# One gathered column of 28 moved from GpSimd to SyncE, and the types' loads to ScalarE's queue

**Trace summary.** How to read it: one execution, slowest core, us unless ns; L and a number is a source line. 1 busy time by engine, 2 the same in 40 slices (tenths; PEclk the granted TensorE clock), 3 DMA queues, 4 the chain that set the end, 5 groups by cost and what they waited for, 6 DMA issues and landing times. The chain is left out here.

```text
span 4521.1 us, 38487 instructions
## 1 busy us (share of the span) xinstructions
PE 2324.7 (51%) x9656; PEld 1490.7 (33%) x9656; DVE 2949.6 (65%) x3905; ACT 955.9 (21%) x1485; POOL 3342.9 (74%) x3131
## 2 busy tenths in 40 slices
PE   6740167766777730000433332067884667666663
PEld 6730044444555520000433332022321444444441
DVE  9986477776888846666311111068885789889884
ACT  0002122212555421111000000045552111111110
POOL 7777777774777747777588888877773777777776
PEclk9975555555899965555555555588997777778776
DMA  1024444442444432222122222255552111111110
GB/s 31 14 69 153 104 95 101 100 97 70 160 157 169 149 100 68 70 68 68 15 6 6 6 6 6 5 150 183 173 180 83 29 28 29 31 30 29 31 29 9
DMA packets 353503, 328.32 MB, mean 73 GB/s; under 512 B 228075, under 2 KB 300342, under 8 KB 352076
## 3 DMA queue, kind: packets, MB, share of 16 engines
q1 hardware_dynamic: 84640, 230.35, 14.3%
q0 software_dynamic: 143616, 45.45, 10.6%
q10 hardware_dynamic: 125024, 50.06, 4.9%
HBM read 170.38 MB, written 156.58 MB: 72 GB/s over the span
## 5 line engine op out<-in xcount | busy, mean ns | idle before, releaser
L549 POOL DMA_INDIRECT ring<-x_table,pos x784 | 777.0, 991 | 351.2 <-issue 243.2
L1489 POOL DMA_INDIRECT sum_table<-e_add_rows,e_add_idx x392 | 613.5, 1565 | 119.6 <-issue 116.3
L2074 PE MATMUL g_pX<-w,g_h_T 128*128 128x512 f32 x784 | 436.2, 707 | 169.0 <-DVEq L1931 169.0
L549 POOL DMA_INDIRECT ring<-h_table,src x392 | 406.1, 1036 | 129.2 <-issue 123.2
L549 POOL DMA_INDIRECT ring<-g_table,pos x392 | 378.3, 965 | 165.0 <-issue 124.4
L1895 POOL DMA_INDIRECT out_x<-g_out_rows,end_index x392 | 408.1, 1041 | 119.5 <-issue 119.5
L549 POOL DMA_INDIRECT ring<-con_table,pos x372 | 381.9, 1027 | 144.7 <-issue 112.8
L348 POOL DMA_INDIRECT x_dst<-in_x,dst x392 | 374.2, 955 | 132.0 <-issue 132.0
L1795 PE MATMUL f_pH<-f_T,w2in 128*128 128x448 f32 x672 | 310.7, 603 | 217.6 <-DVE f_T L1662 217.6
L1544 PE MATMUL e_pS<-e_values,e_equal 128*128 128x18 f32 x784 | 168.8, 378 | 386.6 <-DVEq L1518 320.5
L168 ACT ACTIVATE norm_sq<-norm_xc 128x896 f32<-128x896 f32 x168 | 157.2, 949 | 848.1 <-DVE norm_xc L141 663.9
(11 more groups left out here) (347 smaller groups left out, 5039.3 us busy)
## 6 DMA issues: line engine op xcount, KB each, us to landing
f_sums<-sum_table ACTq DMA_DIRECT2D x126, 238.0 KB
sum_table<-c_zero SPq DMA_DIRECT2D x39, 715.0 KB
rows_near<-con_table SPq DMA_DIRECT2D x1536, 0.1 KB
g_table<-c_g SPq DMA_DIRECT2D x42, 448.0 KB, 2.5
rows_near<-con_table ACTq DMA_DIRECT2D x1024, 0.1 KB
h_table<-a_xp SPq DMA_DIRECT2D x28, 560.0 KB, 3.4
a_x<-in_x SPq DMA_DIRECT2D x28, 448.0 KB, 6.0
b_h_node<-h_table ACTq DMA_DIRECT2D x28, 448.0 KB, 5.0
```

Source lines behind the costliest of these rows:

```text
L549: pool.indirect_dma_start(out=ring[:, t, :], out_offset=None, in_=table, in_offset=bass.IndirectOffsetOnAxis(ap=idx[:, c * C + t:c * C + t ...
L1489: pool.indirect_dma_start(out=g.sums[b], out_offset=bass.IndirectOffsetOnAxis(ap=aidx[:, c % 2, t:t + 1], axis=0), in_=add[:, c % 2, t, :] ...
L2074: last = nc.tensor.matmul(pX[d % 2][:, j * 512:(j + 1) * 512], tsb[:, 0, quad], g.w3[:, (2 * d + j) % 4, :], start=True, stop=True)
```

**Starting point.**

| | us |
|---|---|
| median of 3 runs (4511.86 to 4518.66) | 4512.85 |
| time of the profiled execution | 4522.77 |
| its span | 4521.1 |
| GpSimd busy | 3342.9 (74%) |
| VectorE busy | 2949.6 (65%) |
| TensorE matmul busy | 2324.7 (51%) |
| ScalarE busy | 955.9 (21%) |

**Computes.**

```python
h = jnp.maximum(_layernorm(x, axis=-1), 0.0)
# relations layer, with h, src, dst and the edges' types (86 relations, 16 bases)
x_ = h[src]; y = h[dst]
c = w_comp[etype]
xb = jnp.einsum('ei,bio->ebo', x_, weight)
msg = jnp.einsum('eb,ebo->eo', c, xb)
x_hat = x_ @ A1_w.T + A1_b
y_hat = y @ A2_w.T + A2_b + rel_emb[etype]
a = jnp.tanh(jax.nn.relu(jnp.sum(x_hat * y_hat, axis=-1) / scale))
nei = jax.ops.segment_sum(a[:, None] * msg, dst, num_segments=N)
curr = h[src[last_e]] @ self_loop_weight
h_new = jnp.where((in_deg > 0)[:, None], nei + curr, 0)
x = x + jax.nn.relu(h_new)
```

**Change tried.** SyncE now fetches the last of the 28 columns of chunks 2 to 13, row by row, straight into the ring. VectorE computes the row starts once, ahead of its first chunk, and waits for these rows beside the gathers. GpSimd gathers 27 columns of these chunks. The types' loads are issued by ScalarE between its copies.

```diff
         @block.sync
         def _(sp):
             g.sem.clear_before(sp)
-            for c in range(EC):
-                for i, to in enumerate(parts):
-                    if c:
-                        sp.wait_ge(rel_done, (c - 1) * Q + (QE, Q)[i])
-                    sp.dma_start(etype[:, to], g.etype_rows[c * CE + to.start:c * CE + to.stop].partition_broadcast(NREL)
-                                 ).then_inc(type_here[i], 16)
+            sp.wait_ge(starts_ready, 1)
+            for c in range(2, EC):
+                sp.wait_ge(ring_free, c - 1)
+                fetch_rows(nc, sp, mybir.EngineType.SP, g.T3, starts[:, c:c + 1], ring[:, c % 2, C - 1:C, :], last_here[c % 2])
...
-                gather_rows(pool, g.T3, ring[:, c % 2], g.posI, c, rows[c % 2])
+                gather_rows(pool, g.T3, ring[:, c % 2], g.posI, c, rows[c % 2], hi=C - 1 if c > 1 else C)
...
-                dve.wait_ge(rows[c % 2], GAT * (c // 2 + 1))
+                dve.wait_ge(rows[c % 2], GAT * (c // 2 + 1) - 16 * (c // 2))
+                if c > 1:
+                    dve.wait_ge(last_here[c % 2], 16 * P * (c // 2))
...
+            nc.vector.tensor_scalar(starts[:], g.posF[:, C - 1:ET:C], float(4 * F), None, ALU.mult)
+            dve.drain().then_inc(starts_ready, 1)
...
+            def load_types(c, i):
+                to = parts[i]
+                act.dma_start(etype[:, to], g.etype_rows[c * CE + to.start:c * CE + to.stop].partition_broadcast(NREL)
+                              ).then_inc(type_here[i], 16)
+
+            load_types(0, 0)
+            load_types(0, 1)
...
                 quad(c, (4,))
                 if more:
+                    load_types(c + 1, 0)
...
                 quad(c, (6,))
                 if more:
+                    load_types(c + 1, 1)
```

More of the change, by code:

```diff
@@ L1877, in stage_relations @@
         D = C // 2
+        starts, starts_ready = sb("row_starts", [P, EC], i32), S("starts_ready")
+        last_here = [S("last_here0"), S("last_here1")]
         @block.sync
```

**Effect.** Slower: a run takes 11.9% more time than it did.

| | before | after |
|---|---|---|
| median of 5 runs, us | 4518.14 | 5055.55 |
| span of the profiled execution, us | 4521.1 | 5044.9 |

The ratio is 1.1187 (95% interval 1.1175 to 1.1199): the change makes the kernel 537 us slower. The five runs of the kernel before include the three whose median of 4512.85 us is given above.

The account below looks back on a forecast made before the run. GpSimd was taken to bound the kernel before, SyncE's fetches after: from 3516 us, 12 x 125 = 1505 us to 5021 us, then 95, 36 and 12 us, a span near 5165 us; predicted 5150 us, range 4660 to 5240 us.

Parts of the forecast that it names:

- SyncE becomes the chain that sets the end, from the first centring on, without a stop.: Fetch on SyncE: starts at about 3516 us, when the first chunk is centred, and runs without a stop to 5021 us.
- the ring allows no lead: Relations stage: VectorE, centring a chunk every 66 us, waits for each fetched column; SyncE cannot run ahead in the ring.
- A row costs 0.98 us, a column 125 us, twelve 1505 us.: SyncE's fetch: load, move, transfer about 0.82 us plus gaps, 0.98 us a row; 128 rows 125 us; 12 columns 1505 us.
- A load's time goes by loads and not by values.: SyncE's register load: one value was taken to cost the 0.562 us that a load for four rows had taken.
- The rival: SyncE's load goes by values: tens of ns, column 64 us, about 4507 us; at 140 ns 4570 us. Within 0.2%: chance 0.04.
- The old tail follows behind the last column: 95 us to the last output rows, 36 us of scatters, 12 us.: End of the kernel: 95 us from last centring to last output rows, 36 us scatters, 12 us to the end, as before.
- GpSimd's relief of 15.6 us could bring about 6 us at most, since VectorE is close behind it.: GpSimd loses 12 gathers of about 1.3 us; VectorE's last output rows at 4468.6 us, last scatters from about 4474.5 us.
- GpSimd bounds the kernel: Where the change acts: GpSimd's 784 indirect transfers, about 0.99 + 0.30 and 1.04 + 0.30 us each, with 0.3 us waiting.
- The types' loads in ScalarE's queue cost nothing.: Types' loads, now in ScalarE's queue: they have slack and cost nothing.

**Why the prediction was right in its direction, and off in a size.**

The forecast was 5150 us in a range of 4660 to 5240 us; measured were 5055.55 us against 4518.14 us.

The main cause of the measured outcome: with one register load for each row SyncE issues a row every 0.903 us, so a column of 128 rows takes 115.6 us, while VectorE asks for a new chunk every 66 us on average. VectorE waited 532.2 us for these rows in 12 chunks, and the kernel took 537 us more. Within the row the register load is the dear part, 508 ns. With one load for four rows, and the same rows and transfers, a row took 0.498 us and the kernel 4515.09 us, ratio 1.0001 (0.9991 to 1.001) to before.

- *SyncE becomes the chain that sets the end, from the first centring on, without a stop.* Right. It ran from 3513.7 to 4900.3 us at one pace, and 24% of the span is its chain. With eight columns fetched into a tile that nobody reads, the pace was 0.904 us a row and the kernel took 4514.21 us, so the pace does not come from waiting for VectorE, and only VectorE's wait for the rows costs. That *the ring allows no lead* was too strong: SyncE may start on a column two chunks ahead of its use. With only every second column fetched, each of 115.6 us, VectorE waited for the first one alone, 11.05 us, and the kernel took 4523.8 us against 4514.33 us. With all twelve SyncE was always late, so the lead never came about and the sum did not suffer.
- *A row costs 0.98 us, a column 125 us, twelve 1505 us.* This is the step that missed: 0.903, 115.6 and 1387 us, a term 118 us too large, which is nearly all of the 5165 - 5044.9 = 120 us by which the span was overestimated. The parts had been read from turns of an earlier stage, in which one load served four rows. The load took 508 ns and not 562; the move took its 29 ns; the transfer took 258 ns and not 228; and the gaps were 903 - 795 = 108 ns, where 0.98 - 0.82 = 0.16 us had been put down. The transfer's 228 ns were the median of turns of four, which hid that the first transfer behind each load takes longer: 273 ns in the trace of the kernel before. With one row per load every transfer is such a first one. This error of 30 ns went against the other two, of 54 and some 50 ns: that the sum came out nearer than its parts is luck.
- *A load's time goes by loads and not by values.* Right. It was 508 ns for one value and 563 ns for four in the same stage. Three more values cost 55 ns. The Trainium skill, "DMA: Bandwidth & Descriptors", section "Latency and other measured facts", puts a floor of about 600 ns under such a load and says that the compiler unrolls four times by default to spread it. This trace agrees in kind, as four values per load took the whole loss away, but the medians here, 508 and 563 ns, lie under that floor, and the measurement decides. The rival had a wrong price, though: for a load of 140 ns it gave some 75 us a column and 4570 us. By an estimate from the prediction's own terms a row would then cost 0.98 - 0.42 = 0.56 us, a column some 71 us, and SyncE would be done at 3516 + 12 x 71.4 = 4373 us, ahead of the old last centring at 4374.6 us, so the loss would all but vanish. A row of 0.498 us, 64 us a column, did take it away.
- *The old tail follows behind the last column: 95 us to the last output rows, 36 us of scatters, 12 us.* Right: 4902.7 to 4997.2 us, then 5033.2 us for the start of the last scatter and 5044.9 us for the end, so 94.5, 36.0 and 11.7 us.
- *GpSimd's relief of 15.6 us could bring about 6 us at most, since VectorE is close behind it.* The ceiling held, and even that was not seen: with four rows per load, which keeps the relief and takes the loss away, GpSimd waited 15.5 us for VectorE's output rows and stood idle 4.5 us more ahead of the last chunk's scatters, and the time was that of before within 0.1%. "GpSimd bounds the kernel" was true only by those 6 us: it hardly ever stood still before, but VectorE finished its last rows just ahead of their scatters.
- *The types' loads in ScalarE's queue cost nothing.* Right for the time: with this half alone the kernel took 4515.84 us, ratio 1.0004 (0.9995 to 1.0014). But VectorE took 959.4 us from its first centring to the last output rows and not 955.4 us, in one profile each. Two more kernels with the types' loads moved agree: 959.4 us with four rows per load, and 959.1 us where the rows were fetched for nobody. So this half uses up about 4 us of the 6 that the relief could have brought. The 4 us show as waits of VectorE for TensorE's products, 46.6 us in the stage as against 42.0 us; why these products come later is open.

**What to carry to other kernels.**

Before work is moved to an idle queue, work out how long it takes there and set it against the time between two uses, not against what it takes from the busy engine: here 1.3 us a chunk was taken from GpSimd for 115.6 us of SyncE, in a chunk of 66 us. When such a time is put together from an older trace, read the durations by their place in the turn: a median over four transfers hid the dearer one behind the load, which the new loop issues every time. Where a transfer's address comes from a register, load several values with one instruction: four rows per load took 64 us a column in place of 115.6. And where an engine never stands still, look how far behind it the next one ends: here it was about 6 us, and 15.6 us of relief brought nothing.

**What the runs showed of the hardware that was not expected.**

The same 128-byte transfers, from the same table to the same column of the ring, took SyncE's queue 258 ns each with one value per load and 228 ns each with four, in medians over 1,536. The transfers into the tile that nobody reads, one per load, took 258 ns as well. It is the place behind the load that is dear. Here is one turn of the kernel with four rows per load, its first transfer and the three behind it:

```profile
L1901 SPq DMA_DIRECT2D ring<-x_table x1: 263/263/263, 3601.1 to 3601.1; - x1
...
L1901 SPq DMA_DIRECT2D ring<-x_table x3: 228/228/228, 3601.5 to 3602.1; - x3
```

In medians over all 384 turns of that kernel the first transfer took 263 ns and each of the other three 228 ns; in the 384 turns of SyncE in the earlier stage, in the kernel before, it was 273 and 228 ns. With one row per load every transfer is a first one. What makes the first one longer is open.

Beside that, 1,024 small transfers in SyncE's queue left GpSimd's gathers and scatters at 986 and 1041 ns, where they had been 994 and 1041 ns, and left the time as it was.
